# Selective scan stage: decays in an SBUF ring of five, a short row table, and a first chunk whose normalising and softplus steps run on VectorE and ScalarE

### What does this kernel compute?

```python
def _mamba_forward(hidden_states, in_proj_w, conv_w, conv_b, x_proj_w, dt_proj_w, dt_proj_b, A_log, D, out_proj_w):
    xz = jnp.einsum('bld,ed->bel', hidden_states, in_proj_w)
    x, z = (xz[:, :D_INNER, :], xz[:, D_INNER:, :])
    A = -jnp.exp(A_log.astype(jnp.float32))
    ...                                   # causal convolution with 4 taps
    x = _silu(x + conv_b[None, :, None])
    x_dbl = jnp.einsum('bdl,kd->blk', x, x_proj_w)
    ...                                   # dt_lo, Bmat, Cmat are slices of x_dbl
    delta = jax.nn.softplus(jnp.einsum('blr,dr->bld', dt_lo, dt_proj_w) + dt_proj_b.astype(jnp.float32))

    def step(h, inp):
        d_t, B_t, C_t, x_t = inp
        dA = jnp.exp(d_t[..., None] * A)
        h = h * dA + d_t[..., None] * B_t[:, None, :] * x_t[..., None]
        y_t = jnp.sum(h * C_t[:, None, :], axis=-1)
        return (h, y_t)
    ...
    y = y + jnp.transpose(x, (0, 2, 1)) * D[None, None, :]
    y = y * _silu(jnp.transpose(z, (0, 2, 1)))
    return jnp.einsum('bld,ed->ble', y, out_proj_w)

x = x + _L1_attn_ref(_layernorm(x, axis=-1), ...)      # the Mamba block
```

### Which lines change?

- The table that picks a row of B or C and lays it on all partitions is 96x32 in place of 96x32x128; the matmul reads one column of it, broadcast to 128.
- In the first chunk GpSimd no longer normalises x (12 tiles) nor subtracts from the positive part; VectorE does both, and takes the positive parts and 1 + exp as well. GpSimd keeps the split of B and C in three parts.
- ScalarE and TensorE take the work ahead of the first scan in another order: half of the convolution's diagonals are built early and half in the loop, and the logs come before the rest.
- The decays go to a ring of five SBUF buffers in place of two PSUM banks. A decay waits for the scan five items before it, and three further ones are made ahead of the two Silu passes of a chunk. The ring of states has five buffers in place of six.
- Jobs of the next chunk are shifted by two items, and its x_dbl product is cut in four.

```diff
-    HR, HCR = 6, 4
+    HR, HCR = 5, 4
...
-        pick = pool.sb("row_to_all", [6 * S, 2 * S, P], BF16)
+        pick = pool.sb("row_pick", [6 * S, 2 * S], BF16)
+        decays = pool.sb("decay", [P, 5, BLK])
...
+        SILU_AT, AHEAD = 31, 3
...
-                    pl.affine_select(out=pick[:, :, :], in_=pick[:, :, :], pattern=[[-1, 2 * S], [0, P]],
+                    pl.affine_select(out=pick[:, :], in_=pick[:, :], pattern=[[-1, 2 * S]],
...
-                pl.wait_ge(s_rstd, 2)
-                for n in range(1, NBLK):
-                    normalise(n)
                 left_of_hi(0)
                 low(0, 0)
-                for c in range(C):
-                    positive_less(0, c)
...
-                    pe.matmul(bankBC[:, :], pick[:, n, :], bc3[:, ch % 2, :], start=True, stop=True).then_inc(s_B, 1)
+                    pe.matmul(bankBC[:, :], pick[:, n:n + 1].broadcast_to([6 * S, P]), bc3[:, ch % 2, :], start=True, stop=True).then_inc(s_B, 1)
...
                 def decay(g):
                     ch, j = g // U, g % U
-                    if j == 0:
-                        act.wait_ge(s_de, ch * 2 + 2)
-                    if g >= 2:
-                        act.wait_ge(s_h, g - 1)
-                    act.activation(bankA[g % 2][:, :], delta[:, ch % 2, j % C, :], ACT.Exp,
+                    if j in (0, C // 2):
+                        act.wait_ge(s_de, ch * 2 + 1 + j // 2)
+                    if g >= 5:
+                        act.wait_ge(s_h, g - 4)
+                    act.activation(decays[:, g % 5, :], delta[:, ch % 2, j % C, :], ACT.Exp,
                                    scale=a[:, j % C, j // C:j // C + 1]).then_inc(s_dA, 1)
...
-                    if g + 1 < CHS * U:
+                    if g + 1 < CHS * U and not SILU_AT < j <= SILU_AT + AHEAD:
                         decay(g + 1)
...
                     if what == "silu":
+                        for more in range(AHEAD):
+                            decay(g + 2 + more)
                         silus(ch, k)
...
-                    dve.tensor_tensor_scan(h[:, g % HR, :], bankA[g % 2][:, :], inp[:, step % 2, c, :], first,
+                    dve.tensor_tensor_scan(h[:, g % HR, :], decays[:, g % 5, :], inp[:, step % 2, c, :], first,
                                            ALU.mult, ALU.add).then_inc(s_h, 1)
...
+                def normalise(n):
+
+                    if n >= 2:
+                        dve.wait_ge(s_tr, n - 1)
+                    for t in range(TB):
+                        g = n * TB + t
+                        ins = dve.tensor_scalar(xn[:, n % 2, t, :], x[:, g, :], mv[:, g, 0:1], rstd[:, g:g + 1],
+                                                ALU.subtract, ALU.mult)
+                    ins.then_inc(s_xn, 1)
+
+                def first_positive(c, bank):
+                    dve.wait_ge(s_dp, c + 1)
+                    dve.wait_ge(s_ab, c + 1)
+                    dve.tensor_scalar(dx[:, 0, c, :], bank[:, :], 0.0, None, ALU.max).then_inc(s_re, 1)
+
+                def first_rounding(i):
+                    dve.wait_ge(s_e, i + 1)
+                    dve.tensor_scalar(delta[:, 0, half(i), :], e[:, half(i), :], 1.0, None, ALU.add).then_inc(s_u, 1)
+                    rounding(0, i)
+
+                def first_positive_less(i):
+                    dve.wait_ge(s_t, i + 1)
+                    dve.wait_ge(s_re, C // 2 * (i + 1))
+                    dve.tensor_tensor(dx[:, 0, half(i), :], dx[:, 0, half(i), :], e[:, half(i), :],
+                                      ALU.subtract).then_inc(s_q, C // 2)
```

More of the change, by code:

```diff
@@ L1870, in mamba @@
                    22: ("conv", 2), 23: ("conv", 2), 27: ("conv", 3), 28: ("conv", 3),
-                   31: ("out", 0), 32: ("out", 0), 35: ("dbl", 0), 36: ("dbl", 0),
-                   39: ("dt", 0), 41: ("dt", 1), 43: ("dt", 2), 45: ("dt", 3), 47: ("out", 1), 48: ("out", 1),
-                   51: ("z", 0), 54: ("z", 1), 57: ("z", 2), 60: ("z", 3)}
+                   31: ("out", 0), 32: ("out", 0), 35: ("dbl", 0), 36: ("dbl", 1), 37: ("dbl", 2), 38: ("dbl", 3),
+                   41: ("dt", 0), 43: ("dt", 1), 45: ("dt", 2), 47: ("dt", 3), 49: ("out", 1), 50: ("out", 1),
+                   53: ("z", 0), 56: ("z", 1), 59: ("z", 2), 62: ("z", 3)}
         ACT_JOBS = {2: ("x", 0), 5: ("x", 1), 8: ("x", 2), 11: ("x", 3),
                     15: ("conv", 0), 20: ("conv", 1), 25: ("conv", 2), 30: ("conv", 3), 31: ("silu", 0),
[L1876 to L1881, removed]
+                    40: ("dbl", 0), 42: ("dt", 0), 43: ("mid", 0), 44: ("dt", 1), 45: ("exp", 0), 46: ("dt", 2),
+                    47: ("plus", 0), 48: ("dt", 3), 49: ("exp", 1), 51: ("plus", 1), 52: ("log", 0), 55: ("z", 0),
+                    56: ("log", 1), 58: ("z", 1), 61: ("z", 2), 63: ("z", 3)}
+        POOL_JOBS = {42: ("left", 0), 45: ("low", 0), 51: ("q", 0), 53: ("q", 1), 56: ("q", 2), 58: ("q", 3)}
+        DVE_JOBS = {32: ("history", 0), 34: ("out", 0), 49: ("t", 0), 52: ("out", 1), 53: ("t", 1), 56: ("delta", 0),
+                    57: ("dx", 0), 61: ("delta", 1), 62: ("dx", 1)}
+        SILU_AT, AHEAD = 31, 3
         def half(i):
@@ L1911, in _ @@
             def _(pl):
[L1912 to L1920, removed]
                 def left_of_hi(k):
@@ L1940, in positive_less @@
                     pl.tensor_tensor(dx[:, k % 2, c, :], dx[:, k % 2, c, :], e[:, c, :], ALU.subtract).then_inc(s_q, 1)
-                pl.memset(pick[:, :, :], 0.0).then_inc(s_pk, 1)
+                pl.memset(pick[:, :], 0.0).then_inc(s_pk, 1)
                 for part in range(3):
                     pl.wait_ge(s_pk, part + 1)
-                    pl.affine_select(out=pick[:, :, :], in_=pick[:, :, :], pattern=[[-1, 2 * S], [0, P]],
+                    pl.affine_select(out=pick[:, :], in_=pick[:, :], pattern=[[-1, 2 * S]],
                                      compare_op=ALU.not_equal, fill=1.0, base=-2 * S * part,
                                      channel_multiplier=1).then_inc(s_pk, 1)
-                pl.wait_ge(s_rstd, 2)
-                for n in range(1, NBLK):
-                    normalise(n)
                 left_of_hi(0)
                 low(0, 0)
-                for c in range(C):
-                    positive_less(0, c)
                 for g in range(CHS * U):
@@ L1999, in convolve, with x_dbl @@
                         ins.then_inc(s_cv, 1)
[L2001 to L2004, removed]
+                def x_dbl(k, bank, c):
+                    ins = pe.matmul(bank[0:ROWS, :], wx[:, c, :], xc[:, k % 2, c, :], start=(c == 0), stop=(c == C - 1))
+                    if c == C - 1:
                         ins.then_inc(s_xd, 1)
@@ L2024, in b_on_all @@
                         pe.wait_ge(s_Cs, step)
-                    pe.matmul(bankBC[:, :], pick[:, n, :], bc3[:, ch % 2, :], start=True, stop=True).then_inc(s_B, 1)
+                    pe.matmul(bankBC[:, :], pick[:, n:n + 1].broadcast_to([6 * S, P]), bc3[:, ch % 2, :], start=True, stop=True).then_inc(s_B, 1)
                 def c_on_all(step):
                     pe.wait_ge(s_db, step + 1)
-                    pe.matmul(bankBC[:, :], pick[:, step % S + S, :], bc3[:, step // S % 2, :], start=True,
-                              stop=True).then_inc(s_C, 1)
+                    pe.matmul(bankBC[:, :], pick[:, step % S + S:step % S + S + 1].broadcast_to([6 * S, P]),
+                              bc3[:, step // S % 2, :], start=True, stop=True).then_inc(s_C, 1)
                 def ysum(g):
@@ L2050, in wait_bank @@
                     before = [PE_JOBS[t] for t in sorted(PE_JOBS) if t < j and PE_JOBS[t] != PE_JOBS[j]]
+                    if PE_JOBS[j][0] == "dbl":
+                        if PE_JOBS[j][1]:
+                            return
                     if k == CHS:
@@ L2087, in job @@
                         if not again:
-                            pe.wait_ge(s_cd, 1)
+                            pe.wait_ge(s_cd, which + 1)
                             pe.wait_ge(s_xe, k * C + which + 1)
@@ L2096, in job @@
                     elif what == "dbl":
-                        if not again:
+                        if which == 0:
                             pe.wait_ge(s_xc, k * C + C)
-                        x_dbl(k, bankX, int(again))
+                        x_dbl(k, bankX, which)
                     elif what == "dt":
@@ L2114, in _ @@
                 pe.wait_ge(s_xe, C)
-                for part in range(2):
-                    pe.wait_ge(s_xc, 2 * part + 2)
-                    x_dbl(0, bankY[2], part)
+                for c in range(C):
+                    pe.wait_ge(s_xc, c + 1)
+                    x_dbl(0, bankY[2], c)
                 pe.wait_ge(s_w[W_DT], 16)
@@ L2122, in _ @@
                     steps_product(0, c, bank)
+                turn(1)
                 pe.wait_ge(s_bh, 1)
@@ L2126, in _ @@
                     project(0, c, bankY[c - 1], DI, s_zp)
-                for n in range(1, NBLK):
```

(55 more changed lines are left out.)

### Where does the old version spend its time?

The page is one execution under the profiler, slowest core; times in us unless marked ns, Lnnn a source line. Parts: engine busy times, 40 slices in busy tenths (PEclk is TensorE's granted clock), DMA queues, the critical chain, the costliest instruction groups (busy, mean ns, idle before and its releaser), DMA issues. The chain is left out here.

```text
span 2596.9 us, 35649 instructions
## 1 busy us (share of the span) xinstructions
PE 2291.6 (88%) x11940; PEld 1677.2 (65%) x11940; DVE 1705.1 (66%) x3337; ACT 1175.1 (45%) x2277; POOL 1218.3 (47%) x1047
## 2 busy tenths in 40 slices
PE   5999968999999999999789999897688889877798
PEld 3766757888888888888757776686232333323587
DVE  5344246777777777777554332777588889898776
ACT  4333125555555555555352331431566465644331
POOL 4121236566665656566331122244467666666342
PEclk8999978999999999999979999998699999999999
DMA  3000010000000000000010000100000000000001
GB/s 102 1 1 1 1 58 1 1 13 2 10 4 12 9 1 1 2 1 1 26 45 1 1 1 1 33 19 28 0 1 1 1 0 1 0 1 1 27 25 33
DMA packets 26121, 30.04 MB, mean 12 GB/s; under 512 B 5697, under 2 KB 23361, under 8 KB 25938
## 3 DMA queue, kind: packets, MB, share of 16 engines
q1 hardware_dynamic: 25938, 27.73, 3.4%
HBM read 25.63 MB, written 2.10 MB: 11 GB/s over the span
## 5 line engine op out<-in xcount | busy, mean ns | idle before, releaser
L1971 POOL TENSOR_TENSOR mamba_state_times_C<-mamba_state,mamba_C_on_all 128x512 f32<-128x512 f32 x256 | 330.4, 1312 | 193.0 <-DVE mamba_state L2414 167.9
L1406 POOL TENSOR_SCALAR attn_prob<-attn_prob,attn_inv_row_sum,attn_step_gate 128x256 f32<-128x256 f32 (+7 forms) x256 | 210.7, 824 | 254.7 <-DVE attn_inv_row_sum L1721 252.5
L103 POOL TENSOR_TENSOR gffn_hiddenT_lo<-gffn_gate_up,gffn_hiddenT_hi 128x512 fp32r<-128x512 f32 x88 | 113.4, 1289 | 444.9 <-ACT gffn_hiddenT_hi L688 444.9
L1632 ACT CAST attn_probT_hi<-banks 128x512 fp32r<-128x512 f32 (+3 forms) x384 | 172.2, 484 | 237.0 <-PE banks L1520 236.9
L2045 PE MATMUL banks<-mamba_state_times_C,all_ident 128*128 128x512 f32 x512 | 263.1, 618 | 8.9 <-POOL mamba_state_times_C L1971 7.1
L103 DVE TENSOR_TENSOR attn_probT_lo<-banks,attn_probT_hi 128x512 fp32r<-128x512 f32 (+3 forms) x384 | 200.1, 549 | 61.0 <-ACT attn_probT_hi L1632 59.1
L1714 DVE TENSOR_REDUCE attn_row_max<-banks 128x1 f32<-128x256 f32 (+7 forms) x256 | 192.2, 751 | 65.9 <-PE banks L1511 65.3
L2251 ACT ACTIVATE banks<-mamba_delta,mamba_A 128x512 f32<-128x512 f32 x256 | 176.6, 691 | 81.3 <-DVE mamba_state L2414 79.9
L1624 ACT ACTIVATE attn_prob<-banks,attn_minus_max 128x256 f32<-128x256 f32 (+7 forms) x256 | 192.3, 751 | 39.6 <-DVE attn_minus_max L1716 39.0
L746 DVE TENSOR_TENSOR gffn_gate_up<-gffn_silu_gate,banks 128x512 f32<-128x512 f32 x88 | 60.5, 687 | 217.7 <-PE banks L642 190.7
L107 PE MATMUL banks<-attn_probT_hi,attn_v_hi 128*128 128x256 f32 (+1 forms) x640 | 184.4, 288 | 15.5 <-DVE attn_probT_lo L103 15.5
(11 more groups left out here) (398 smaller groups left out, 6685.8 us busy)
## 6 DMA issues: line engine op xcount, KB each, us to landing
rffn_w<-in_f_w SPq DMA_DIRECT2D x16, 256.0 KB, 2.8
gffn_raw_w<-in_f_gate_proj_w SPq DMA_DIRECT2D x2, 1408.0 KB, 6.4
gffn_raw_w<-in_f_up_proj_w SPq DMA_DIRECT2D x2, 1408.0 KB, 9.3
gffn_raw_w<-in_f_down_proj_w SPq DMA_DIRECT2D x2, 1408.0 KB, 6.4
all_x<-in_x SPq DMA_DIRECT2D x1, 2048.0 KB, 8.3
attn_wq<-in_at_wq SPq DMA_DIRECT2D x4, 512.0 KB, 4.0
attn_wo<-in_at_wo SPq DMA_DIRECT2D x4, 512.0 KB, 3.8
rffn_w<-in_f_w SPq DMA_DIRECT2D x16, 128.0 KB, 2.7
```

The costliest lines, as they stand in the source:

```text
L103: return eng.tensor_tensor(lo, value, hi.bitcast(F32), ALU.subtract)
L1406: pl.tensor_scalar(pr, pr, rden[:, n:n + 1], step_gate[:, b, i, h:h + 1], ALU.mult, ALU.mult).then_inc(s_sp, 1)
L1971: pl.tensor_tensor(hc[:, g % HCR, :], h[:, g % HR, :], call[:, g // C % 2, :], ALU.mult).then_inc(s_hc, 1)
```

### How fast was the old version?

| | |
|---|---|
| time, median of 3 runs | 2595.55 us (2595.1 to 2595.61) |
| the profiled execution: its own time, and its span | 2598.6 us, 2596.9 us |
| busy of the span: TensorE, VectorE, ScalarE, GpSimd | 88%, 66%, 45%, 47% |
| start of the stage's first instructions | 1800.6 us |
| first scan starts, last starts | 1875.3 us, 2407.7 us |
| of 1875 to 2412 us: VectorE busy, GpSimd busy | 473.6 us, 351.4 us |

### What did the forecast say?

VectorE was taken to bound the scan loop. From 2595.5 us, 115 lost in the loop less 24 gained ahead of it gave 2687 us, put at 2695 for imperfect interleaving; range 2550 to 2760 us.

### What happened to the run time?

New time over old: 1.0257, so slower.

| | before | after |
|---|---|---|
| time, median of 4 runs | 2595.32 us | 2661.64 us |
| ratio, 95% interval | | 1.0257 [1.0239, 1.0275] |
| span of the profiled execution | 2596.9 us | 2659.8 us |
| stage begins to first scan | 74.7 us | 49.2 us |
| first scan to last scan's start | 532.4 us | 621.0 us |

The change costs 66 us. The profiled execution after took 2661.49 us by its own time, at its median; the one before took 2598.6 us, 3.3 us above its own, so the rows of the two differ by 63 us where the medians differ by 66. The stage's first instruction starts at 1800.57 us before and at 1797.93 us after. Ahead of the first scan 25.5 us are gained; from the first scan to the start of the last 88.6 us are lost.

A forecast was written before the change was run, and what follows sets the result against it.

The forecast's parts named there:

- other waits: Scan loop: some 30 us of waits added to 622 us of VectorE work and exclusion, giving 652 us for 537.
- What bounds the loop: Scan loop: VectorE bounds it, busy for 474 of 537 us, while GpSimd's 256 products hide behind it.
- The exclusion: Scan loop: a scan with two SBUF inputs excludes GpSimd's product with C, as other VectorE instructions with two SBUF inputs do.
- The size of it: Scan loop: 282 us of products no longer run beside scans, 134 us fit beside input products, leaving 148 us.
- The last 8 us: Whole kernel: 2687 us raised to 2695 because VectorE and GpSimd will not interleave ideally.
- The gain ahead of the loop: Ahead of the first scan: about 24 us gained, less GpSimd interference and waiting, net of work VectorE takes over.
- The first four normalising instructions: Ahead of the loop: the first normalising, 12.60 us beside GpSimd's table, should fall to about 2 us.
- The 11.47 us in which VectorE waited for GpSimd's subtractions: Ahead of the loop: this 11.47 us wait mostly goes.
- The ring of five: Scan loop: ends most of the 34 us of scans waiting for decays; about 25 us gained if scans don't exclude GpSimd.
- The strongest way to the other side: Scan loop: a scan doesn't exclude GpSimd, only gains remain, about 2547 us; chance of a faster kernel 0.25.

### Why was the prediction right, with its other waits too large?

The main cause of the 66 us is that a scan with both inputs in SBUF and a GpSimd product exclude each other. In the loop VectorE's busy time rose from 471.5 to 610.5 us for the same instructions, with the scans at a mean of 1.74 us in place of 1.24 and GpSimd's products at 1.91 in place of 1.31. With the decays put back in two PSUM banks (none made ahead), and all else of the change kept, the kernel took 2573.6 us, and scans and products were back at 1.24 and 1.32 us. With two decay buffers in SBUF in place of those two banks it took 2675.3 us, so the place alone is 101.7 us. With GpSimd's products cut to 16 of 512 columns and the rest left out, the changed kernel took 2554.4 us (107.2 us less), and the one with the decays back in PSUM 2573.5 us (0.1 us less).

Point by point:

- What bounds the loop: said to be VectorE, with GpSimd hidden behind it. Right: in the changed kernel VectorE was busy for 610.5 of the loop's 622.3 us, and while the decays lay in PSUM, cutting GpSimd's products changed the time by 0.1 us.
- The exclusion was read from places of the trace before where VectorE ran an instruction with two SBUF inputs (a 1.20 us product of delta and x, beside which five GpSimd products took 7.20 us in place of 6.3), and carried over to the scan, which in this block had always read its decay from PSUM. The runs bear it out. The Trainium skill, in the page SBUF — State Buffer, section "Who interferes with whom", states it as a rule: a VectorE instruction with two SBUF inputs contends with a GpSimd instruction that reads SBUF, since its second input comes through a read interface that the two share, and the one that comes second is blocked. The trace of the changed kernel agrees, for the scan too: a scan that came during a GpSimd product took 2.28 us in place of 1.20, and ended 1.08 us after the product.
- The size of it: 148 us were forecast, the part of GpSimd's products that doesn't fit beside the input products. Measured: 139 us more VectorE busy time in the loop, of which the scans are 130.6 us. Four scans in a row took 6.68 us in place of 4.60, which is two waits of about 1.04 us, and 64 x 2.08 = 133 us; the other two products run beside the input product, which reads PSUM.
- The terms that were too large: the loop was forecast to lose 115 us and lost 88.6. Exclusion was 9 us too large (148 against 139); the rest is the other waits, put at 30 us where VectorE idled for 11.8. The last 8 us, added because the engines wouldn't interleave ideally, weren't there either. Hence 2695 us forecast and 2661.6 us measured.
- Where the waits went: the scans waited for decays for 34.3 us before the change, for 56.1 us with the change but two PSUM banks, for 38.4 us with two SBUF buffers in their place, and for 7.0 us with five. So the slowed scans took off 18 us, as they leave ScalarE more time, and the deeper ring 31 us. The input products' wait for B, 27.1 us before, was 4.2 us already with the PSUM banks, where no scan is slowed: it went with other edits of the change, likely with the matmul for B that is issued one item earlier. The prediction didn't count on that, and no run undoes that edit alone.
- The gain ahead of the loop: 24 us forecast, 25.5 us measured (74.7 to 49.2 us from the stage's start to the first scan). The first four normalising instructions of VectorE fell from 12.60 to 1.38 us once GpSimd built a table of 96x32 and not 96x4096 beside them. They read one SBUF tensor and two columns of numbers, so this isn't the case of the scan, and no run separates what had stretched them. The 11.47 us in which VectorE waited for GpSimd's subtractions went with the subtractions.
- The ring of five: a gain of about 25 us in the loop was put on it for the case without exclusion. Measured: 13.7 us with exclusion (two buffers in SBUF against the changed kernel), and 19.1 us without it (2573.5 against 2554.4 us, both with the short products; here the place of the decays differs as well, and the scans that read SBUF are still stretched by 9 us in all). With exclusion the ring took 31 us off VectorE's idle time, but its busy time rose by some 15 us, as the scans' mean went from 1.69 to 1.74 us. So the ring does what it is built for, and its place costs seven times as much.
- The strongest way to the other side, a scan that doesn't exclude GpSimd, was priced at 2547 us. With the products cut to 16 columns, which nearly removes the contention, the kernel took 2554.4 us, so the price was fair and only its condition didn't hold.
- The five state buffers, the shifted jobs and the broadcast table: left out of the sum. With PSUM decays and all of them kept, the loop took 533.4 us between its first and last scan against 532.4 us before, so together they cost about nothing; one by one they weren't measured.
- TensorE's mean granted clock fell in the loop from 0.95 to 0.88 of its upper level, 2.4 GHz, and its busy time rose from 434.8 to 476.4 us. That isn't what held VectorE: in the changed kernel's loop no wait of VectorE ended with TensorE (of its 11.6 us of waits 7.8 were for decays and kept states, and 3.8 ended with nothing that the profile names), and with PSUM decays the loop had its old length at a mean clock of 0.92. With two SBUF buffers in place of the two PSUM banks the clock fell to 0.87, so the fall came with the longer loop.

### What carries over to other kernels?

Before an operand of a VectorE instruction is moved from PSUM to SBUF, count how many SBUF tensor inputs it then has, and whether GpSimd runs beside it: here 256 scans went from one to two, and the move alone cost 101.7 us where the deeper ring that it made room for gave back 13.7. Here the trace before had the evidence: look for another instruction with two SBUF inputs next to a GpSimd one, and compare the durations with their own minimum. Such a wait counts as busy time in both engines' rows, so look at mean against minimum per instruction, not at idle time.

### What did the runs show of the hardware that was not expected?

- A GpSimd product of 16 columns, which takes 277 ns on average beside scans that read PSUM, takes 740 ns beside scans with two SBUF inputs, and its median rose from 0.22 to 1.05 us. The scans lose little to it, 1265 ns in place of 1210 for those without a carried state. So both engines wait, and how much each loses goes by what the other's instruction has left to run.
- With full products both sides lose about the same: 0.89 us for a GpSimd product (2.16 for 1.27) and 1.08 us for a scan (2.28 for 1.20) in one passage of the changed kernel's loop. When they started, the other's instruction had 1.03 and 1.20 us left to run, so nearly all of what is left is waited out, but for the last 0.12 to 0.14 us.
- ScalarE's write of a decay takes 718 ns on average to SBUF and 691 ns to PSUM. Over 256 decays that is 7 us, on an engine that was busy for 294 of the changed loop's 622 us, so the place cost nothing to speak of there.
